# A state-space layer and expert layer on 8 cores: the 64-channel tile projected with its neighbour columns

## What was changed

The C tile moves from one PSUM bank to two halves of two banks, each 258 columns wide: every one of its four products now reads one column of x more on each side, so that both outer taps of C read all 256 columns of a half at a shift, and the products and taps of C's boundary columns go away. The product for z's 64 channels moves from the end of the projections to right behind C's. AF's products into C's step tile run ahead of those from C, and the block-diagonal product of C into itself is cut into two halves. The second input buffer is laid out so that a core's tokens lie side by side.

```diff
     LEAD_1, NSMALL = lead_1.shape[1], 2 * 7 + 2 * NX + 1
-    LEAD_2 = CR + T + 1
-    X_F, X_O = LEAD_1 - (T + 2), LEAD_1 + CR
+    LEAD_2 = T + CR
+    X_F, X_O = LEAD_1 - (T + 2), LEAD_1 - 1
     IN_ZC, IN_ZA = slice(0, CR), slice(CR, CR + P)
...
         wz_sb = sb("wz_sb", [P, CR + P])
-        win_a, win_c = lead[:, X_F - P:X_F], lead[:, LEAD_1:LEAD_1 + CR]
+        win_a, win_c = lead[:, X_F - P:X_F], lead[:, LEAD_1 + T:LEAD_1 + T + CR]
         x_front, x_own = lead[:, X_F + 1:X_F + 1 + T], lead[:, X_O:X_O + T]
...
         conv = sb("conv", [P, 3, T])
+        by_half = conv[:, C].rearrange("p (n t) -> p n t", n=2)
         xconv = sb("xconv", [P, 3, T])
...
         psA = psum("psA", [P, 2 * T])
-        psC = psum("psC", [P, T])
         psZ = psum("psZ", [P, 2 * T])
         psZA, psZC = psZ[:, 0:T], psZ[:, T:2 * T]
-        psD = psum("psD", [P, 3, T])
-        psDF, psDO, psDC = psD[:, 0], psD[:, 1], psD[:, 2]
+        psD = psum("psD", [P, 4, T])
+        psDF, psDO, psDC, psC = psD[:, 0], psD[:, 1], psD[:, 2], psD[:, 3]
         ps_dt = (psDF, psDC, psDO)
-        ps_halo = psDC[:, 0:6]
+        ps_wide = psD[:, 2:4, 0:HALF + 2]
+        ps_halo = psZC[:, HALF:HALF + 2]
         ps_carry = psC[:, T - 1:T]
...
         bank_of = [0, 1, 2, 3] + [1 - k % 2 for k in range(4, NX)]
-        g_banks, u_banks = (psDF, psC[:], psZC, psZA), (psDO, psDC, psA[:, 0:T], psA[:, T:2 * T])
+        g_banks, u_banks = (psDF, psC, psZC, psZA), (psDO, psDC, psA[:, 0:T], psA[:, T:2 * T])
         ps_g, ps_u = [g_banks[b] for b in bank_of], [u_banks[b] for b in bank_of]
...
                 pe.wait_ge(lead_loaded[1], 16)
-                for n, x in enumerate((x_front, x_own)):
+                for n in range(2):
                     for r in range(2):
-                        last = pe.matmul(psC[ROWS[r], HALVES[n]], win_c, x[:, HALVES[r]], start=(n == 0), stop=(n == 1))
+                        first = X_F + n * T + r * HALF
+                        last = project(ps_wide[ROWS[r], n], win_c, lead[:, first:first + HALF + 2])
                 last.then_inc(projected, 1)
+            def project_z_c():
+                pe.wait_ge(wz_loaded, 16)
+                for r in range(2):
+                    first = X_O + r * HALF
+                    last = project(psZC[ROWS[r], 0:HALF], wz_sb[:, IN_ZC], lead[:, first:first + HALF])
+                last.then_inc(z_projected, 1)
+
             def halo():
-                across = X_O - X_F - 1
-                lefts = (lead[:, X_F:X_F + T + 1:T], lead[:, X_F + HALF:X_F + HALF + across + 1:across])
-                rights = (lead[:, X_F + HALF + 1:X_F + HALF + across + 2:across],
-                          lead[:, X_F + T + 1:X_F + T + across + 2:across])
-                for at, x in ((slice(0, 2), lefts), (slice(2, 4), rights)):
-                    for r in range(2):
-                        pe.matmul(ps_halo[ROWS[r], at], win_c, x[r], start=True, stop=True)
-                pe.matmul(ps_halo[:, 4:6], win_a, lead[:, X_O:X_O + T + 1:T],
-                          start=True, stop=True).then_inc(halo_projected, 1)
+                pe.matmul(ps_halo, win_a, lead[:, X_O:X_O + T + 1:T], start=True, stop=True).then_inc(halo_projected, 1)
...
                 project(psA[:, T:2 * T], win_a, x_own).then_inc(projected, 1)
-                pe.wait_ge(wz_loaded, 16)
                 project(psZA, wz_sb[:, IN_ZA], x_own).then_inc(z_projected, 1)
-                for r in range(2):
-                    last = project(psZC[ROWS[r], 0:HALF], wz_sb[:, IN_ZC], x_own[:, HALVES[r]])
-                last.then_inc(z_projected, 1)
...
-            def steps_to_c():
-
-                for n, u in enumerate((AF, AO)):
-                    for r in range(2):
-                        last = pe.matmul(psDC[ROWS[r], HALVES[n]], wdt_sb[:, DT_AC], xconv[:, u, HALVES[r]],
-                                         start=False, stop=(n == 1))
-                last.then_inc(dt_multiplied, 1)
+            def steps_to_c(n):
+
+                for r in range(2):
+                    last = pe.matmul(psDC[ROWS[r], HALVES[n]], wdt_sb[:, DT_AC], xconv[:, (AF, AO)[n], HALVES[r]],
+                                     start=(n == 0), stop=(n == 1))
+                if n == 1:
+                    last.then_inc(dt_multiplied, 1)
...
                 step_from(psDF, DT_AA, AF, start=True)
+                pe.wait_ge(convolved, 4)
+                steps_to_c(0)
                 pe.wait_ge(silu_done, 2)
                 steps_from_c(0)
-                pe.wait_ge(edges_added, 2)
-                step_from(psDC, DT_CC, C, start=True)
+                for half in HALVES:
+                    pe.matmul(psDC[:, half], wdt_sb[:, DT_CC], xconv[:, C, half], start=False, stop=False)
                 pe.wait_ge(from_c_half, 2)
...
                 pe.wait_ge(silu_done, 3)
-                steps_to_c()
+                steps_to_c(1)
                 step_from(psDO, DT_AA, AO, stop=True).then_inc(dt_multiplied, 1)
...
             project_x()
+            project_z_c()
             halo()
...
-            psum_in = (psA[:, 0:T], psC[:], psA[:, T:2 * T])
             def middle_tap(u):
                 act.wait_ge(projected, u + 1)
-                act.activation(conv[:, u], psum_in[u], ACT.Identity, scale=const(u, W1),
-                               bias=const(u, CB)).then_inc(middle_done, 1)
+                out, ps = ((conv[:, AF], psA[:, 0:T]), (by_half, ps_wide[:, :, 1:HALF + 1]),
+                           (conv[:, AO], psA[:, T:2 * T]))[u]
+                act.activation(out, ps, ACT.Identity, scale=const(u, W1), bias=const(u, CB)).then_inc(middle_done, 1)
...
                 act.wait_ge(halo_projected, 1)
-                act.wait_ge(convolved, 1 if u == AF else 7)
-                at = 4 if u == AF else 5
+                act.wait_ge(convolved, 1 if u == AF else 5)
+                at = 0 if u == AF else 1
                 act.activation(conv[:, u, T - 1:T], ps_halo[:, at:at + 1], ACT.Identity, scale=const(u, W2),
...
-            convolved_at, edges_at = (2, 6, 8), (1, 0, 2)
+            convolved_at, edges_at = (2, 4, 6), (1, 0, 2)
...
             def silu_z(t):
-                act.wait_ge(z_projected, t + 1)
+                act.wait_ge(z_projected, 2 - t)
                 out, ps = ((sz_a[:], psZA), (sz_c[:], psZC[:, 0:HALF]))[t]
...
-                by_half = conv[:, C].rearrange("p (n t) -> p n t", n=2)
-                ps = psC[:].rearrange("p (n t) -> p n t", n=2)
-
-                def tap_c(at, src, w):
-                    dve.scalar_tensor_tensor(out=by_half[:, :, at], in0=src, scalar=const(C, w), in1=by_half[:, :, at],
-                                             op0=ALU.mult, op1=ALU.add).then_inc(convolved, 1)
+                def tap_c(at, w):
+                    dve.scalar_tensor_tensor(out=by_half, in0=ps_wide[:, :, at:at + HALF], scalar=const(C, w),
+                                             in1=by_half, op0=ALU.mult, op1=ALU.add).then_inc(convolved, 1)
                 dve.wait_ge(middle_done, 2)
-                tap_c(slice(1, HALF), ps[:, :, 0:HALF - 1], W0)
+                tap_c(0, W0)
                 dve.wait_ge(convolved, 3)
-                tap_c(slice(0, HALF - 1), ps[:, :, 1:HALF], W2)
-                dve.wait_ge(convolved, 4)
-                dve.wait_ge(edges_added, 1)
-                tap_c(slice(0, 1), ps_halo[:, 0:2].unsqueeze(2), W0)
-                tap_c(slice(HALF - 1, HALF), ps_halo[:, 2:4].unsqueeze(2), W2)
+                tap_c(2, W2)
...
                 tap(AO, slice(0, T), psum_A[:, T - 1:2 * T - 1], W0)
-                dve.wait_ge(convolved, 7)
+                dve.wait_ge(convolved, 5)
                 tap(AO, slice(0, T - 1), psum_A[:, T + 1:2 * T], W2)
...
             "lead_1": cat([small, z(P, 62 - small.shape[1]), x_cols[:, :P], stream[:, :T + 2]], 1),
-            "lead_2": cat([x_cols[:, P:], stream[:, T + 1:], z(P, 63)], 1),
+            "lead_2": cat([stream[:, T + 2:], x_cols[:, P:], z(P, 64)], 1),
             **shared,
...
```

## The program it belongs to

```python
xz = einsum('bld,ed->ble', x, W_in)
x_inner, z = split(xz, 2)                         # 192 channels each
xc = conv1d(x_inner, conv_w, taps=3, padding=(1, 1), depthwise) + conv_b
x_conv = silu(xc)
dt = softplus(einsum('blc,ec->ble', x_conv, dt_w) + dt_b)
A_exp = exp(A * dt)
y = cumsum(x_conv * dt * A_exp, axis=1) * A_exp
y = (y + x_conv * Dp) * silu(z)
x = layernorm(x + y @ W_out.T)
# then a routed expert layer (8 experts, top 2, one shared) and a second layernorm
```

## The kernel as it stood

| what | before |
| --- | --- |
| time, median of 3 runs | 56.65 us (56.55 to 56.91) |
| the profiled execution, its time | 56.61 us |
| its span, slowest core | 54.3 us (53.2 to 54.3 over the cores) |
| TensorE matmuls busy | 48.7 us (90%), 290 instructions |
| VectorE busy | 36.2 us (67%), 86 instructions |
| ScalarE busy | 36.4 us (67%), 70 instructions |
| chain that ended last | TensorE 77%, VectorE 8%, ScalarE 8% |
| granted TensorE clock, all slices | 9 tenths or more of full speed |

### One profiled run, no edit

One profiled execution on the slowest core, in us unless ns is written; L12 is line 12 of the kernel. 1 busy time (PEld: TensorE's weight loads), 2 busy tenths in 40 slices (PEclk: granted clock), 3 DMA queues, 4 the chain that ended last, 5 costly groups with the idle time before them and its releaser, 6 DMA issues.

```text
span 54.3 us, 903 instructions; the slowest of 8 cores (53.2 to 54.3 us)
## 1 busy us (share of the span) xinstructions
PE 48.7 (90%) x290; PEld 37.6 (69%) x290; DVE 36.2 (67%) x86; ACT 36.4 (67%) x70; POOL 26.5 (49%) x42
## 2 busy tenths in 40 slices
PE   4999999999999999998699999999999999999000
PEld 4994173323459989877498888887889989997000
DVE  0000539999559499976578889294999699934810
ACT  4400087999969999908868977619890967936610
POOL 6988950198000059799900099806928557200000
PEclk9999999999999999999999999999999999999999
DMA  0789899996100000000000000000000000000032
GB/s 0 120 225 321 116 244 278 307 260 256 48 0 0 12 0 0 0 0 0 0 6 0 0 0 0 6 0 0 0 12 0 0 0 0 0 0 0 0 108 85
DMA packets 1988, 3.27 MB, mean 60 GB/s; under 512 B 192, under 2 KB 1216, under 8 KB 1984
## 3 DMA queue, kind: packets, MB, share of 16 engines
q1 hardware_dynamic: 1984, 3.22, 22.5%
HBM read 2.95 MB, written 0.26 MB: 59 GB/s over the span
## 4 chain that ended last, share of the span: by engine, by line
PE 77%; DVE 8%; ACT 8%; issue 1%; ACTq 0%; DVEq 0%
PE psD L248 7%; PE psZ L253 5%; PE psD L290 4%; PE psA L256 4%; PE psD L243 3%; PE psD L241 3%; PE psD L242 3%; DVE conv L733 3%; PE psZ L241 3%; PE psA L243 3%; PE psA L241 3%; PE psZ L243 3%; PE psZ L242 3%; PE psA L242 3%; DVE conv L718 3%; PE psD L295 2%
## 5 line engine op out<-in xcount | busy, mean ns | idle before, releaser
L248 PE MATMUL psD<-const-float32-0.0 128*128 128x128 f32 x24 | 5.0, 377 | 0.8 <-PEq L1159 0.8
L248 PEld LDWEIGHTS psD<-const-float32-0.0 128*128 128x128 f32 x24 | 4.5, 284 | 0.7 <-issue 0.7
L936 DVE CAST pick_r<-pick 128x1024 fp32r<-128x1024 f32 x1 | 0.8, 756 | 6.1 <-POOL pick L1019 6.1
L524 ACT ACTIVATE conv<-psA,lead 128x512 f32<-128x512 f32 x2 | 1.5, 769 | 4.7 <-PE psA L256 4.7
L1040 POOL TENSOR_TENSOR decayed_z_c<-ae,sz_c 128x256 f32<-128x256 f32 x1 | 0.7, 735 | 5.9 <-ACT ae L557 5.9
L718 DVE SCALAR_TENSOR_TENSOR conv<-psA,lead,conv 128x511 f32<-128x511 f32 (+1 forms) x4 | 3.0, 748 | 0.9 <-ACT conv L524 0.8
L1072 POOL TENSOR_TENSOR w_l<-w_raw,w_h 128x768 fp32r<-128x768 f32 x2 | 3.6, 1808 | 0.0
L1088 POOL TENSOR_TENSOR h_l<-term,h_h 128x512 fp32r<-128x512 f32 x2 | 2.6, 1298 | 1.9 <-ACT h_h L645 1.9
L1088 POOL TENSOR_TENSOR h_l<-conv,h_h 128x512 fp32r<-128x512 f32 x2 | 2.6, 1294 | 2.0 <-ACT h_h L645 2.0
L290 PE MATMUL psD<-xconv,wdt_sb 128*128 128x512 f32 x6 | 3.4, 645 | 0.0
L638 ACT ACTIVATE s_act<-psC,lead 128x512 f32<-128x512 f32 x4 | 2.7, 687 | 0.7 <-PE psC L243 0.5
(11 more groups left out here) (231 smaller groups left out, 165.1 us busy)
## 6 DMA issues: line engine op xcount, KB each, us to landing
w_raw<-w_dram SPq DMA_DIRECT2D x3, 384.0 KB, 10.0
w_raw<-w_dram SPq DMA_DIRECT2D x1, 576.0 KB, 9.4
lead<-lead_dram SPq DMA_DIRECT2D x1, 352.0 KB, 3.8
lead<-lead_dram SPq DMA_DIRECT2D x1, 288.5 KB, 4.1
out_dram<-o_tm SPq DMA_DIRECT2D x2, 128.0 KB, 2.1
wdt_sb<-w_dt_dram SPq DMA_DIRECT2D x1, 224.0 KB, 5.5
wout_gate<-w_out_gate_dram SPq DMA_DIRECT2D x1, 132.0 KB, 5.6
wz_sb<-w_z_dram SPq DMA_DIRECT2D x1, 96.0 KB, 3.9
```

The lines of the kernel that those rows point to most:

```text
L248: pe.matmul(dst[:, 0:P], nothing, nothing, start=True, stop=True)
```

## Forecast, written ahead of the run

A chain between engines bounds the end: C's silu, TensorE's step products, AO's softplus on ScalarE. The 0.36 us wait plus 0.15 us earlier start gave 0.51; 56.65 - 0.5 = 56.15 us, 8 in 10 between 55.75 and 56.6.

## On the chip

The edit saved 0.73% of the run time.

| what | before | after |
| --- | --- | --- |
| time, median of 13 runs each | 56.52 us | 56.16 us (55.79 to 56.34) |
| ratio, 95% interval | 1 | 0.9927 (0.9900 to 0.9953) |
| ratio once more, in a second series of runs | 1 | 0.9936 (0.9906 to 0.9965) |
| profiled execution, its time | 56.61 us | 56.32 us |
| span of its slowest core | 54.3 us | 54.0 us |

The kernel became faster by 0.7%; by the ratio that is 0.41 us of 56.5.

A forecast was written before the change was run, and what follows sets the result against it.

The forecast's parts named there:

- the wide product and the order as one piece: On TensorE, fewer boundary products start AF's step product about 0.4 us earlier, making room for AF's products ahead of C's silu.
- the way to the end: From the last softplus to the kernel's end: its 0.51 us earlier start should reach the end whole, 56.65 - 0.5 us.
- what makes the room: On TensorE, eight of ten small boundary matmuls (7.49 to 8.01 us) go, about 0.4 us; moved z product costs nothing.
- what the order takes out of the way: Between C's silu and AO's product on TensorE: half of AF's products into C, 0.50 of 1.01 us, leaves.
- the wait that was to go: ScalarE's 0.36 us wait for AO's product ahead of the last softplus vanishes; 0.15 us earlier start adds to it.
- C's silu: On ScalarE, C's silu (start 11.01 us) gains little, because ScalarE is in z's silu until 10.97 us.
- The feared other side: z's large product comes late, holding C's silu back some 0.4 us on ScalarE; gain lost, 56.6 to 56.8 us.

## Review

### Why the prediction was right in its time and wrong in some of its steps

**The main cause.** The predicted time was 56.15 us, the measured one 56.16. That they meet to 0.01 us is partly luck: the forecast took 0.5 us off 56.65, the median of three runs of the old kernel, whose median over thirteen was 56.52, and what came off was 0.36 us by the medians and 0.41 by the ratio. The kernel became faster because TensorE, which in the changed kernel works without a gap from the projections to AO's step product, gets through that stretch about 0.53 us sooner, and ScalarE's last softplus waits for it. Undoing single parts shows what the 0.53 us are made of. With z's 64-channel product back in its old place the last softplus came 0.35 us later (time 0.9989 of before); with the eight records of the small boundary products back, 0.18 us later. Together that is the 0.53, though the two were not undone in one run. The new order of the step products is what lets it count: without it the last softplus came 0.38 us later, since TensorE then stands idle until C's silu is done. The order alone, in the old kernel, brought nothing (ratio 1.0012). How far the time itself bears this out: z's place just shows in it, and 24 small records, three times the eight, do clearly (1.0024); eight records (0.9900) and the old order (0.9958) cannot be told from the changed kernel's 0.9927 within their intervals, and for these two the evidence is the trace.

**Right: the wide product and the order as one piece, and the way to the end.** The prediction had the boundary products make room on TensorE ahead of C's silu and AF's products into C's tile use it. The room was there: AF's step product started 0.41 us earlier, as forecast. The wide product itself cost nothing, as forecast: C's product took 0.93 us to the next start with 256 columns and 0.92 with 258. The prediction also had the gain reach the end whole; from the last softplus to the first output product it was 6.68 us before and 6.69 after, and the 0.41 us by which the time fell have an interval (0.27 to 0.57, from the ratio's) that holds 0.53.

**Wrong: what makes the room.** All 0.4 us were put down to the eight records of the small boundary products, and the moved z product was said to cost nothing that lies on the path. Eight tenths of the 0.52 us that all ten records hold TensorE was too much for the eight: in the profile before, the two that stay start at 7.76 us, so the eight take 0.27 and the two 0.25. Put back, the eight cost 0.18 us, 23 ns each, and 24 cost 0.65, 27 ns each. The Trainium skill, page "TensorE: Matmul & The Clock Gate", section "Back-to-back issue gap", has an issue floor of about 25 ns for products of up to 64 columns; the 23 and 27 ns lie close to it.

The moved z product did more than cost nothing: it gained. In its old place AF's step product starts 0.24 us later, which is the rest of the 0.41, and itself takes 0.11 us more. With z's product at the end of the projections, TensorE goes from 128 columns of weights to 64 and back once more than with it beside C's, which has 64 columns too, and the rows next to such a change are the longer ones: AF's step product of 512 columns took 1.06 us behind a 64-column one and 0.95 behind a 128-column one. Behind the 64-column one the load of its weights began only when it started itself (both at 10.04 us); behind the 128-column one the load began 0.13 us ahead of it (10.06 and 10.19). The page "TensorEngine Tiling (Array Packing)" of the Trainium skill, section "Key Properties", says that changing the tiling mode drains TensorE; the 0.35 us agree with that. Only the place was tried here, not the width by itself, so that the width is the reason is argued and not shown.

**Wrong in size: what the order takes out of the way.** Half of the eight records behind AO's silu, 0.50 us of 1.01, was to leave. They did leave, but four records by themselves take 0.58 us from start to next start, so the stretch from the products of C to AO's product went from 3.33 to 2.91 us, 0.42 less. What was missing came from the other side: the products from C started 0.10 us earlier, where the prediction had hardly anything. That AO's product came 0.52 us earlier against the forecast 0.5 rests on these two errors offsetting each other.

**Wrong: the wait that was to go.** The 0.36 us that ScalarE waited ahead of the last softplus were to vanish, with 0.15 us of earlier start making up the sum. The wait is still 0.36 us after the change. ScalarE's stream came 0.36 to 0.37 us earlier, not 0.15: AO's silu went from 5.72 to 5.35 us behind AF's middle tap and the first softplus from 7.66 to 7.30, since both edge taps had lain in front of AO's taps; with two such taps put back AO's silu was at 5.72 again. Since TensorE sets this start, that earliness is worth little: with those taps back the last softplus came only 0.10 us later, and the ratio was 0.9907. The sum of 0.51 us came close to the 0.53 although this step was wrong, because it was TensorE's gain that counted, and that had been forecast as 0.5.

**Small: C's silu.** It was expected hardly earlier, as ScalarE would be in z's silu until just before it. It started 0.14 us earlier. Before, it began at 11.01 us as soon as the edge taps on VectorE were through; after the change it begins at 10.99 while z's silu runs from 10.51 for 0.59 us, so two independent ScalarE instructions overlap by about 0.1 us in the records.

**The feared other side did not come.** z's large product was to arrive so late that it held C's silu back. z's silu started 3.65 us behind the middle tap of AF before and after, and C's silu came earlier, not later. The margin was small, though: with 24 small records ahead of AO's projection, which makes z's large product 0.65 us later, z's silu started at 4.17 and C's at 4.66 instead of 4.13. Even then the products from C did not wait for it: TensorE was at AF's products into C's tile until 5.50, and C's silu ended at 5.29.

### What to carry to other kernels

Where two engines arrive at a wait almost together, find out with a small added load on each which one it is: here 0.35 us on VectorE cost 0.1, and 24 tiny records on TensorE cost all of their 0.65. Look at which products stand next to each other, too: here the place of one product beside another of equal weight width was worth 0.35 us, eight tiny records 0.18. A new order gives nothing without room for what it moves ahead, and room gives little without the order that fills it: such parts are priced together and then undone one at a time.

### What the runs showed of the hardware that was not expected

- A product next to a change between 64 and 128 columns of weights took about 0.1 us more for each such change. To the next start, a product of 512 columns took 0.86 us with 128-column products before and after it, 0.95 with a change after it and 1.06 with a change before and after; four float32 records of 128 x 64 by 256 took 0.58 us between two changes, eight in a row 1.01. A change is not the only thing that lengthens a product: AO's projection took 0.94 with no change on either side, right after the small boundary product of two columns.
- A product of only two columns cost 23 to 27 ns a record, and each float32 product is two records.
- The first product of 512 columns took 1.20 to 2.08 us on the eight cores before and 1.13 to 2.07 after, while the granted clock of that stretch reads 1.00, the 2.4 GHz level. Sixteen multiplications by zero took 3.75 us at the start of the kernel before and 2.03 us at 20.88, both under a reading of 1.00. The first product shifts whole cores by up to 1 us, more than the change; why it differs was not looked into.
